# A causal mask added by VectorE in the row maximum's pass, in place of mask products on TensorE

## The edit

The 64 mask matmuls go. VectorE's `reduce_max` becomes one `tensor_tensor_reduce`: it reads the score row from PSUM and a mask row from SBUF (bf16, zeros and then the last 128 columns of the mask), adds them, multiplies by -1, writes the negated masked row back to the same PSUM place, and keeps the minimum, which is the negated maximum. ScalarE's exponential takes `scale=-1.0`. The mask is turned once at the start: GpSimd reorders it, TensorE transposes it, ScalarE writes it as bf16. The identity comes by a transfer of its own ahead of the first weights, without copies by GpSimd.

```diff
--- before.py
+++ after.py
@@ -34,6 +34,7 @@
 EPS = 1e-5
 MAX_THR = 1.0 / 8.0
 SCALING = 2.0
+FAR = 3e38
 
 
 
@@ -112,6 +113,8 @@
 ROOT_AT = (5, 12)
 FIRST_LOW_AT = (2, 3, 6, 9, 15, 20)
 FIRST_ROTATE_AT = (7, 13, 13, 17)
+MASK_TURN_AT = 3
+MASK_COPY_AT = 4
 FIRST_ROT_LOW_AT = (12, 13, 13, 18)
 
 
@@ -232,8 +235,7 @@
         cos_sin = sb("cos_sin", [P, 2, S])
         cos_sin_q = sb("cos_sin_q", [P, 2, SQ])
         ident = sb("ident", [P, P])
-        ident_b = sb("ident_b", [P, P], bf16)
-        mask_b = sb("mask_b", [P, P], bf16)
+        mask = sb("mask", [P, S], bf16)
         bias = sb("bias", [P, H + 2 * GROUPS])
         row_max = sb("row_max", [P, ST])
         row_sum = sb("row_sum", [P, ST])
@@ -247,7 +249,7 @@
         eps = sb("eps", [P, 1])
         bthr_wide = sb("bthr_wide", [P, 2])
 
-        consts = rot[:, ROT - 1, 0:2 * P]
+        mask_in, mask_by_head = crossed[:, 0:P], crossed[:, P:2 * P]
         residual = cos_sin[:, :, :].rearrange("p a s -> p (a s)")\
             .rearrange("p (t n) -> p t n", n=HID)
         wb_parts = v[:, 0, :, :, :].rearrange("p a t d -> p a (t d)")\
@@ -260,6 +262,7 @@
         ring = ctx.enter_context(nc.psum_tensor("ring", [P, RING, CH], f32))
         attended = ctx.enter_context(nc.psum_tensor("attended", [P, CH], f32))
 
+        mask_turned = attended[:, 0:P]
         roots = attended[:, P:P + 5 * XT].rearrange("p (a t) -> p a t", a=5)
         summed_out = ctx.enter_context(nc.psum_tensor("summed_out", [P, QT, HID], f32))
 
@@ -269,10 +272,11 @@
         def bank(kind, n):
             return ring[:, place[kind, n] % RING, :]
 
-        const_in = sem("const_in")
+        ident_in, mask_loaded = sem("ident_in"), sem("mask_loaded")
+        mask_zeroed, mask_moved = sem("mask_zeroed"), sem("mask_moved")
+        mask_done, mask_ready = sem("mask_done"), sem("mask_ready")
         qtable_in, bias_in, bthr_in = sem("qtable_in"), sem("bias_in"), sem("bthr_in")
         table_in = [sem("table_in0"), sem("table_in1")]
-        const_ok = sem("const_ok")
         bthr_ok = sem("bthr_ok")
         xq_in = [sem(f"xq_in{t}") for t in range(QT)]
         x_in = [sem(f"x_in{n}") for n in range(TC)]
@@ -470,8 +474,9 @@
 
             for t in range(QT):
                 sp.dma_start(wo_raw[:, t, :], xq[t * P:(t + 1) * P, :]).then_inc(xq_in[t], 16)
+            sp.dma_start(ident[:, :], masks[:, 2 * P:3 * P]).then_inc(ident_in, 16)
             load_wq(0)
-            sp.dma_start(consts, masks[:, P:3 * P]).then_inc(const_in, 16)
+            sp.dma_start(mask_in, masks[:, P:2 * P]).then_inc(mask_loaded, 16)
             load_x(0)
             load_x(1)
             load_wk(0)
@@ -559,12 +564,9 @@
                     .then_inc(rot_lo, 1)
 
             pool.memset(eps[:, :], EPS).then_inc(eps_ready, 1)
-            pool.wait_ge(const_in, 16)
-            pool.tensor_copy(ident[:, :], consts[:, P:2 * P]).then_inc(const_ok, 1)
-            pool.tensor_copy(mask_b[:, :].rearrange("p (r i) -> p r i", r=RH),
-                             consts[:, 0:P].rearrange("p (i r) -> p r i", r=RH))\
-                .then_inc(const_ok, 1)
-            pool.tensor_copy(ident_b[:, :], consts[:, P:2 * P]).then_inc(const_ok, 1)
+            pool.wait_ge(mask_loaded, 16)
+            pool.tensor_copy(mask_by_head.rearrange("p (r i) -> p r i", r=RH),
+                             mask_in.rearrange("p (i r) -> p r i", r=RH)).then_inc(mask_moved, 1)
             first_low = {"q": low_q, "k": low_k, "v": low_v}
             for g in range(-1, GROUPS + 1):
                 for s in range(STEPS):
@@ -700,7 +702,7 @@
                 if t == TC:
                     to = to.rearrange("p (a n) -> p a n", a=2)
                 act.activation(to, score_row(t), ACT.Exp, bias=row_max[:, t:t + 1],
-                               accum_out=row_sum[:, t:t + 1]).then_inc(exp_done, 1)
+                               scale=-1.0, accum_out=row_sum[:, t:t + 1]).then_inc(exp_done, 1)
 
             def prob_high(c):
                 _, n = blocks(c)
@@ -723,6 +725,9 @@
             first_high = {"q": high_q, "k": high_k, "v": high_v}
             for g in range(-1, GROUPS + 1):
                 for s in range(STEPS):
+                    if g == -1 and s == MASK_COPY_AT:
+                        act.wait_ge(mask_done, 1)
+                        copy(mask[:, S - P:S], mask_turned).then_inc(mask_ready, 1)
                     for n in first(g, s, FIRST_ROOT_AT):
                         first_root(n + 1)
                     for t in first(g, s, X_NORM_AT):
@@ -797,7 +802,6 @@
                     dve.wait_ge(wk_lo, 1)
                 elif u == 2:
                     dve.wait_ge(rotated, 1)
-                    dve.wait_ge(const_ok, 3)
                 elif u:
                     dve.wait_ge(rotated, u)
                 if u < UNITS:
@@ -833,9 +837,14 @@
             def highest(n):
                 g, t = divmod(n, ST)
                 dve.wait_ge(scored, n + 1)
-                dve.reduce_max(row_max[:, t:t + 1], score_row(t), AX.XY if t == TC else AX.X,
-                               negate=True)\
-                    .then_inc(max_ready, 1)
+                if n == 0:
+                    dve.wait_ge(mask_zeroed, 1)
+                    dve.wait_ge(mask_ready, 1)
+                allowed = mask[:, S - (t + 1) * P:S]
+                if t == TC:
+                    allowed = allowed.rearrange("p (a n) -> p a n", a=2)
+                dve.tensor_tensor_reduce(score_row(t), score_row(t), allowed, -1.0, FAR, ALU.add, ALU.min,
+                                         row_max[:, t:t + 1]).then_inc(max_ready, 1)
 
             def norm(n):
                 g, t = divmod(n, ST)
@@ -934,6 +943,7 @@
                 dve.tensor_scalar(x_row(t), x_row(t), rstd[:, 0, t:t + 1], rstd[:, 1, t:t + 1],
                                   ALU.mult, ALU.add).then_inc(xqn_ready, 1)
 
+            dve.memset(mask[:, 0:S - P], 0.0).then_inc(mask_zeroed, 1)
             for t in range(QT):
                 statistics(t)
             variances(0)
@@ -1071,13 +1081,9 @@
                 n_keys = (TC + 1) * P // 2 if t == TC else min(CH, (t + 1) * P)
                 for at in range(0, (t + 1) * P, n_keys):
                     n_keys = min(n_keys, (t + 1) * P - at)
-                    diagonal = at + n_keys == (t + 1) * P
                     mm = product(row[:, at // n_keys, :] if t == TC else row[:, at:at + n_keys],
                                  parts(qT[:, g % 2], slice(t * P, (t + 1) * P)),
-                                 parts(kT[:, g % 2], slice(at, at + n_keys)), last=not diagonal)
-                last = row[:, 1, n_keys - P:n_keys] if t == TC else row[:, t * P:(t + 1) * P]
-                mm = pe.matmul(last, mask_b[:, :], ident_b[:, :],
-                               start=False, stop=True)
+                                 parts(kT[:, g % 2], slice(at, at + n_keys)))
                 mm.then_inc(scored, 1)
 
             def turn_prob(c):
@@ -1162,9 +1168,16 @@
             do = {"turn": turn, "proj": project, "v": project_v, "out": project_out,
                   "last": project_last, "gate": gate_products, "base": base_products,
                   "gturn": lambda _: turn_gated(), "moe": moe_products}
-            pe.wait_ge(const_ok, 3)
+            def turn_mask():
+                pe.wait_ge(mask_moved, 1)
+                pe.matmul(mask_turned, mask_by_head, ident[:, :],
+                          is_transpose=True).then_inc(mask_done, 1)
+
+            pe.wait_ge(ident_in, 16)
             for g in range(-1, GROUPS + 1):
                 for s in range(STEPS):
+                    if g == -1 and s == MASK_TURN_AT:
+                        turn_mask()
                     for kind, n in fill(g, s):
                         do[kind](n)
                     for n in of_group(g, s, SCORE_AT):
```

## The program it belongs to

```python
H = 32; G = 8; D = 128; HID = 512                # x: (2, 1024, 512) float32
xn = _layernorm(x)
q, k, v = xn @ Wq + bq, xn @ Wk + bk, xn @ Wv + bv   # 32 query heads, 8 key/value heads
q, k = _rope(q, pos), _rope(k, pos)
scores = jnp.einsum('bgrsd,bgtd->bgrst', qg, k) / jnp.sqrt(jnp.float32(D))
causal = jnp.tril(jnp.ones((S, S), dtype=bool))
scores = jnp.where(causal[None, None, None], scores, jnp.finfo(scores.dtype).min)
probs = jax.nn.softmax(scores, axis=-1)
ctx = jnp.einsum('bgrst,bgtd->bgrsd', probs, v)
attn = ctx @ Wo + bo
# ffn: a dense product and a gated low-rank mixture of 8 experts of rank 16, on the same xn
return x + attn + ffn(xn)
```

## Baseline

| | before |
|---|---|
| median time | 378.65 us |
| profiled execution, span of its slowest core | 376.3 us |
| TensorE busy | 347.4 us (92%), 2176 matmuls |
| granted TensorE clock, mean of that core | 0.986 |
| VectorE busy | 267.1 us (71%), 514 instructions |
| ScalarE busy | 186.2 us (49%) |
| GpSimd busy | 198.3 us (53%) |
| chain that ended last | TensorE 85%, VectorE 7% |

### Profiler output for the unedited kernel

The page is one execution under the profiler, slowest core; times in us unless marked ns, Lnnn a source line. Parts: engine busy times, 40 slices in busy tenths (PEclk is TensorE's granted clock), DMA queues, the critical chain, the costliest instruction groups (busy, mean ns, idle before and its releaser), DMA issues.

```text
span 376.3 us, 5969 instructions; the slowest of 8 cores (373.9 to 376.3 us)
## 1 busy us (share of the span) xinstructions
PE 347.4 (92%) x2176; PEld 306.6 (81%) x2176; DVE 267.1 (71%) x514; ACT 186.2 (49%) x371; POOL 198.3 (53%) x138
## 2 busy tenths in 40 slices
PE   0665999979999999999999999999999999998996
PEld 0564988869898898898988998888989888887785
DVE  3587378866877687858787787678775878775652
ACT  3554334553453555474455455445636535653550
POOL 1634555754284635862574438753757357640560
PEclk9997899989999999999999999999999999999999
DMA  6952103050202203050312030330212031272011
GB/s 191 288 207 84 41 18 112 2 165 3 79 35 58 84 6 108 30 167 2 111 30 101 13 111 2 103 94 22 91 57 86 0 113 31 71 151 86 0 56 57
DMA packets 12701, 28.86 MB, mean 77 GB/s; under 512 B 1536, under 2 KB 1664, under 8 KB 12672
## 3 DMA queue, kind: packets, MB, share of 16 engines
q1 hardware_dynamic: 12672, 28.47, 24.4%
HBM read 27.94 MB, written 0.52 MB: 76 GB/s over the span
## 4 chain that ended last, share of the span: by engine, by line
PE 85%; DVE 7%; DMA 2%; ACT 2%; issue 1%; SPq 1%; ACTq 0%; DVEq 0%
PE ring L1001 36%; PE attended L1001 13%; PE summed_out L1001 13%; PE scores L1001 13%; PE ring L1091 8%; DMA prob<-in_x 2%; DVE crossed L822 2%; DVE rot L819 1%; PE scores L1079 1%; DVE stats L900 1%; ACT prob L702 1%; ACT prob L670 1%; DVE xnT L787 1%; DVE prob L845 1%; PE summed_out L1018 1%
## 5 line engine op out<-in xcount | busy, mean ns | idle before, releaser
L702 ACT ACTIVATE prob<-scores,row_max 128x128 f32<-128x128 f32 (+3 forms) x64 | 47.4, 741 | 79.1 <-DVE row_max L836 79.1
L851 DVE TENSOR_TENSOR probT<-ring,probT 128x512 fp32r<-128x512 f32 (+1 forms) x80 | 49.8, 632 | 22.6 <-ACT probT L608 22.3
L1001 PE MATMUL scores<-kT,qT 128*128 128x512 f32 (+4 forms) x288 | 64.0, 353 | 1.0 <-ACT prob L702 0.8
L1001 PE MATMUL attended<-probT,v 128*128 128x512 f32 (+3 forms) x288 | 62.6, 353 | 1.1 <-DVE probT L851 1.1
L523 POOL TENSOR_TENSOR wo_parts<-wo_raw,wo_parts 128x512 fp32r<-128x512 f32 x28 | 39.7, 1419 | 41.6 <-ACT wo_parts L608 41.6
L608 ACT ACTIVATE probT<-ring 128x512 fp32r<-128x512 f32 (+1 forms) x80 | 43.9, 555 | 35.4 <-PE ring L1091 33.1
L552 POOL TENSOR_TENSOR rot<-rot,crossed 128x512 f32<-128x512 f32 x31 | 40.0, 1290 | 35.0 <-DVE crossed L822 35.0
L1001 PEld LDWEIGHTS attended<-probT,v 128*128 128x128 f32 x288 | 46.9, 190 | 8.3 <-DVE probT L851 2.1
L1001 PEld LDWEIGHTS scores<-kT,qT 128*128 128x128 f32 x288 | 47.8, 192 | 6.2 <-issue 1.0
L523 POOL TENSOR_TENSOR wq_parts<-wq_raw,wq_parts 128x1024 fp32r<-128x1024 f32 x15 | 36.1, 2410 | 28.5 <-ACT wq_parts L608 28.5
L836 DVE TENSOR_REDUCE row_max<-scores 128x1 f32<-128x128 f32 (+3 forms) x64 | 47.0, 753 | 5.5 <-PE scores L1079 4.7
(11 more groups left out here) (100 smaller groups left out, 440.6 us busy)
## 6 DMA issues: line engine op xcount, KB each, us to landing
wq_raw<-in_wq SPq DMA_DIRECT2D x14, 512.0 KB, 3.8
wo_raw<-in_wo SPq DMA_DIRECT2D x28, 256.0 KB, 3.2
prob<-in_x SPq DMA_DIRECT2D x4, 512.0 KB, 11.0
wk_raw<-in_wk SPq DMA_DIRECT2D x8, 256.0 KB, 4.3
wv_raw<-in_wv SPq DMA_DIRECT2D x4, 512.0 KB, 3.5
cos_sin<-in_tables SPq DMA_DIRECT2D x2, 512.0 KB, 12.5
wq_raw<-in_wbase SPq DMA_DIRECT2D x2, 512.0 KB, 4.7
wq_raw<-in_wo SPq DMA_DIRECT2D x2, 512.0 KB, 3.4
```

What stands on the lines that cost most here:

```text
L702: act.activation(to, score_row(t), ACT.Exp, bias=row_max[:, t:t + 1], accum_out=row_sum[:, t:t + 1]).then_inc(exp_done, 1)
L851: dve.tensor_tensor(probT[:, c % PARTS, LO, 0:n], bank("pt", c)[:, 0:n], probT[:, c % PARTS, HI, 0:n].bitcast(f32), ALU.subtract)\
L1001: mm = pe.matmul(to, lhs[a], rhs[b], start=first and n == 0, stop=last and n == 2)
```

## Forecast, written ahead of the run

The prediction took TensorE, busy for 92% of the span, to set the time. From 378.65 us it took 4.5 for the mask products and added 1.2 for the new pass: 375.3 us, range 373.3 to 379.5.

## Timing with the edit

The kernel needs nearly the same time, 0.18% less.

The kernel after takes 378.04 us (median of 20 runs) against 378.62 us before (20 runs): ratio 0.9982, 95% interval 0.9974 to 0.9991. That is 0.6 us, where 3.3 us was forecast. The profiled execution's slowest core spans 376.0 us (376.3 before). In some executions one die runs at a lower clock and the kernel takes 387 us or more (one of the 20 after); the medians, ratios and counts here leave those out.

What follows compares the result with a forecast made beforehand.

Steps and rivals of the forecast that it cites:

- I expect nothing from it: TensorE's granted clock, 0.986 on average before the change: no gain or loss of time was expected from it.
- 64 products x 0.07 us = 4.5 us leave a path without slack: Mask products on TensorE's chain, eight a group: removing all 64 at 0.07 us each saves 4.5 us.
- The new pass costs 0.06 to 0.3 us on a group's last row, 1.2 us in all: VectorE's maximum on each group's last row, without slack: eight groups give back 0.5 to 2.4 us, taken as 1.2.
- The start adds no more than tenths: Kernel start: one added transpose, costing no more than tenths of a microsecond.
- TensorE's first transposes begin sooner but the product waits for VectorE and x: Kernel start: earlier identity could let first transposes go 1 us sooner, but the next product waits for VectorE, which awaits x.
- The rival: New VectorE pass at half the reduction's rate: last rows cost 9.6 us against 4.5 saved, 383.8 us; chance of slower 0.16.

## Review

### Why the prediction was wrong

The forecast was 375.3 us, 3.3 us faster; measured were 378.04 us, 0.6 us faster. Range and direction held, the size did not. Of the 2.7 us that are missing, 1.4 us are mask products that were worth 3.1 us and not 4.5, and 1.2 us are TensorE's clock; the new start took 0.35 us more (not resolved), and the new pass 0.2 us less than the 1.2 us put on it. The products are the larger term, the clock the one that the prediction put at nothing.

**TensorE's clock, which the prediction took as unchanged ("I expect nothing from it"): the first failing step, and the reason why only a third of the gain showed.** Without the mask products in the first group of heads, the clock falls to half of full speed (1.2 of 2.4 GHz) for 6.8 us near 79 us on a third of the cores, where before it fell for 3.4 us on some and not at all on others. Cores with that fall (mean clock below 0.98) took 375.9 us on the mean, those with a mean clock of 0.984 to 0.987 took 373.4, and in 18 of 19 executions at least one of the eight had it. In the traces a fall of 6.8 us makes the second group of heads 2.5 us longer and one of 3.4 us makes it 1.2 to 1.4 us longer. Since the slowest core is the metric, this took 1.2 of the 1.8 us that the change is worth at one clock (the difference between 1.8 and the measured 0.6). Filling TensorE's 2.6 us wait, in whose last half microsecond the fall begins, with useless transposes gave 376.28 us, and the same in the kernel before only 377.78; putting the products back in the first group alone gave 377.08 us. None of these shows a core below 0.98. The stretch from 80 to 90 us has a granted clock of 0.68 in the kernel after, 0.83 in before and 1.00 with the wait filled. What stays open is in which way the first group's products matter: without them TensorE reaches the wait 0.4 us sooner after its first score product, and the wait is 2.63 us long and not 2.50; no run changed one of these alone.

**"64 products x 0.07 us = 4.5 us leave a path without slack": the second failing step.** The path had no slack, but it was not TensorE's alone. With the products and their replacement both left out, cores at the same clock were 3.1 us shorter and a group's period fell by 0.35 us, not 0.56. At the start of each group two products went and the stretch grew from 2.61 to 2.71 us, because the transposes on either side now wait: for the scaling of the last row, and for a PSUM bank that VectorE empties. The products of the fifth score row grew from 0.95 us with their mask product to 1.04 us without, since they wait for the exponential of the fourth. VectorE's and ScalarE's latencies ran beside those products and set the time there as much as TensorE did. A row of the chain with 0.07 us tells what lay on the chain, not what comes back when it goes.

**"The new pass costs 0.06 to 0.3 us on a group's last row, 1.2 us in all".** The pass itself was sized well: 1216 ns for 1024 elements against 1224, and an accumulator read of 116 ns. But with the products kept, the period of a group grew by 0.02 us only; with the products gone by 0.06 us. Over the kernel it cost 0.6 us beside the products and 1.0 us without them (cores at one clock), and most of that comes from the last group, where the pass made VectorE 0.06 us later against GpSimd, GpSimd's instruction went first, and VectorE's scaling of 1024 elements took 1.84 us in place of 0.75. The sum was about right by luck: on a group's last row the pass cost a few hundredths of a microsecond, and the contest with GpSimd was not foreseen. (By its own terms, 0.06 and up to 0.3 more for the accumulator read, the range ran to 0.36 us a row and 2.9 us in all, not 2.4.)

**"The start adds no more than tenths"** is not contradicted: the new start alone gave 1.0009 of before's time, interval 0.9998 to 1.0019. The step that TensorE's first transposes begin sooner but the product waits for VectorE and x was right in the trace: on the slowest core of each kernel they began at 8.2 us and not 9.9, and the product's wait for the low part of x rose from 2.9 to 3.7 us.

**The rival**, a pass at half the reduction's rate, so about 2.4 us for 1024 elements, did not come about: it took 1.22 us.

Together: 3.1 us from the products, less 1.0 for the pass and 0.35 for the start is 1.8 us at one clock; less 1.2 us of clock on the slowest core is the measured 0.6 us.

### What to carry to other kernels

A share of the chain is no forecast of what the removal of an instruction gives, here 3.1 of 4.5 us: look, for each instance, at what the next instruction on that engine would wait for, and count only those where that is long done. On several cores the time is that of the worst one, so look at the granted clock core by core ahead of sizing a small gain, above all where TensorE waits once for 2 to 3 us: such a wait can be worth filling for itself: 1.8 us here, and 0.4 to 0.6 us in the kernel before.

### What the runs showed of the hardware

- The fall of TensorE's clock came with a single wait of 2.6 us (77.5 to 80.15 us on core 3 of the kernel after) and began near 79.5 us, and 20 transposes of the identity in it, whose results nobody reads, kept the clock at full speed. The Trainium skill, "TensorE: Matmul & The Clock Gate", section "HAM oscillation — how this bites in real kernels", tells of a kernel whose waits of about 3 to 5 us for transfers, between bursts of matmuls, bring TensorE's clock to half each time. The trace agrees in kind, with 0.68 of full speed over the 10 us from 80 us on; here a shorter wait was enough on some cores, and on others with the same wait the clock did not fall.
- VectorE's scaling of 128x1024 f32 within SBUF took 0.75 us where it began 0.07 us ahead of GpSimd's 128x512 add, and GpSimd's then took 1.82 us; where the two began within 0.02 us, GpSimd's took 1.29 us and the scaling 1.84 us, on eight of eight cores. The Trainium skill, "SBUF — State Buffer", section "Who interferes with whom", says that the two engines share a port pair for such instructions and that whoever issues first holds it while the other blocks; the trace agrees in that only one of the two was slowed each time. Which of them had issued first it does not tell: in its rows the scaling never starts behind GpSimd's on the eight cores of the kernel after.
- The VectorE pass that adds, negates, takes the minimum and writes the row back to PSUM runs as fast as the plain maximum (1216 and 1224 ns for 1024 elements).
